# Attention and mixture-of-experts block: the turn of the probabilities waits row by row

## What was changed

The turns with j = 0 (steps 0 and 4) no longer wait once for all rows of their half. They transpose the four rows in the order 3, 2, 1, 0 (7, 6, 5, 4), which is the order in which they are normalised, and ahead of each transpose they wait for that row. Turns with j > 0 have no wait on `normed` any more (the turn with j = 0 of the same half runs ahead of them on the same engine), and take their blocks in descending order too. The wait for the bank stays.

```diff
             def turn(n, s):
                 u, j = STEPS[s]
-                pe.wait_ge(normed, BLOCKS * n + 4 * (u + 1))
                 pe.wait_ge(p_split, CREDIT + NSTEP * n + s - 1)
-                for i in range(max(j, 4 * u), 4 * (u + 1)):
+                for i in reversed(range(max(j, 4 * u), 4 * (u + 1))):
+                    if j == 0:
+                        pe.wait_ge(normed, BLOCKS * n + PLACE[i] + 1)
                     mm = pe.transpose(turned[s % 2][:, P * (i - 4 * u):P * (i - 4 * u + 1)],
                                       probs[:, PROB_AT[i] + P * j:PROB_AT[i] + P * (j + 1)], eye[:])
                 mm.then_inc(p_turned, 1)
```

## What the kernel has to compute

```python
q = (x @ Wq + bq).reshape(Bsz, Tlen, NUM_HEADS, HEAD_DIM)
...
scores = jnp.einsum('bhqd,bkd->bhqk', q, k) * scale
scores = jnp.where(causal[None, None, :, :], scores, jnp.finfo(scores.dtype).min)
probs = jax.nn.softmax(scores, axis=-1)
attn = jnp.einsum('bhqk,bkd->bhqd', probs, v)
...
return out @ Wo
```

## Baseline

| | |
|---|---|
| median of 3 runs | 1077.75 us (1075.74 to 1080.69) |
| the profiled execution | 1075.74 us, span 1073.9 us |
| PE, TensorE matmul | 1023.5 us busy, 95% |
| DVE, VectorE | 801.8 us, 75% |
| ACT, ScalarE | 653.3 us, 61% |
| POOL, GpSimd | 564.9 us, 53% |
| turns, L1255 on PE | 1152 matmuls, 186.7 us busy, idle before 16.8 us, of it 15.0 us for POOL probs L439 |
| first and last turn start | 31.3 and 704.1 us |

### Profiler output for the unedited kernel

One profiled execution on the slowest core, in us unless ns is written; L12 is line 12 of the kernel. 1 busy time (PEld: TensorE's weight loads), 2 busy tenths in 40 slices (PEclk: granted clock), 3 DMA queues, 4 the chain that ended last, 5 costly groups with the idle time before them and its releaser, 6 DMA issues.

```text
span 1073.9 us, 20814 instructions
## 1 busy us (share of the span) xinstructions
PE 1023.5 (95%) x5556; PEld 860.8 (80%) x5556; DVE 801.8 (75%) x2027; ACT 653.3 (61%) x1330; POOL 564.9 (53%) x636
## 2 busy tenths in 40 slices
PE   5999999999999999999999999988999999999997
PEld 4888888888888888888888888767877777777886
DVE  6787886778777687787777877868687677777664
ACT  2676675566767467676556766656565565556554
POOL 3655554555555455555355555426655555555654
PEclk9999999999999999999999999999999999999999
DMA  7100000000000000000000000000000000000000
GB/s 247 40 1 0 0 0 1 1 0 0 0 0 0 0 0 0 0 0 0 0 1 1 0 0 0 21 1 1 4 7 11 1 10 10 0 10 2 10 11 11
DMA packets 12902, 10.75 MB, mean 10 GB/s; under 512 B 2080, under 2 KB 11968, under 8 KB 12480
## 3 DMA queue, kind: packets, MB, share of 16 engines
q1 hardware_dynamic: 12864, 10.30, 3.1%
HBM read 8.20 MB, written 2.10 MB: 10 GB/s over the span
## 4 chain that ended last, share of the span: by engine, by line
PE 68%; DVE 14%; issue 7%; POOL 7%; ACT 2%; DVEq 1%; POOLq 0%; DMA 0%; SPq 0%; ACTq 0%
PE mixed L344 18%; PE turned L1255 11%; PE scores L344 9%; PE turned L344 7%; PE project L344 5%; POOL probs L439 5%; PE scores L1245 5%; PE scores L1247 5%; PE scores L1246 4%; DVE probs L609 3%; DVE probs L930 2%; DVE pT_hl L620 2%; PE scores L1415 2%; POOL pT_hl L538 1%; DVE probs L934 1%
## 5 line engine op out<-in xcount | busy, mean ns | idle before, releaser
L1023 ACT ACTIVATE pT_hl<-turned 128x512 fp32r<-128x512 f32 (+3 forms) x384 | 187.1, 488 | 162.1 <-PE turned L1255 148.7
L620 DVE TENSOR_TENSOR pT_hl<-turned,pT_hl 128x512 fp32r<-128x512 f32 (+3 forms) x384 | 212.8, 556 | 80.2 <-ACT pT_hl L1023 77.1
L344 PE MATMUL mixed<-pT_hl,v_hl 128*128 128x512 f32 (+3 forms) x1152 | 269.1, 358 | 0.5 <-DVE pT_hl L620 0.4
L538 POOL TENSOR_TENSOR pT_hl<-probs,pT_hl 128x512 fp32r<-128x512 f32 x136 | 176.0, 1295 | 147.1 <-ACT pT_hl L1134 146.8
L439 POOL TENSOR_SCALAR probs<-probs,rtotal 128x512 f32<-128x512 f32 (+7 forms) x256 | 190.0, 752 | 82.2 <-DVE rtotal L614 82.1
L1255 PE MATMUL turned<-eye,probs 128*128 128x128 f32 x1152 | 186.7, 275 | 16.8 <-POOL probs L439 15.0
L344 PEld LDWEIGHTS mixed<-pT_hl,v_hl 128*128 128x128 f32 x1152 | 186.3, 190 | 20.2 <-DVE pT_hl L620 0.7
L1255 PEld LDWEIGHTS turned<-eye,probs 128*128 128x128 f32 x1152 | 140.3, 141 | 56.8 <-issue 25.8
L1015 ACT ACTIVATE probs<-probs,nmax 128x512 f32<-128x512 f32 (+6 forms) x224 | 160.6, 717 | 30.8 <-DVE nmax L609 27.4
L609 DVE CUSTOM_DVE_ANT_0 probs<-scores,mask_row 128x512 f32<-128x512 f32 (+6 forms) x224 | 152.6, 684 | 17.3 <-PE scores L1247 14.3
L930 DVE SCALAR_TENSOR_TENSOR probs<-scores,b,probs 128x512 f32<-128x512 f32 x128 | 95.8, 748 | 81.7 <-PE scores L344 70.9
(11 more groups left out here) (148 smaller groups left out, 1429.4 us busy)
## 6 DMA issues: line engine op xcount, KB each, us to landing
out_dram<-x SPq DMA_DIRECT2D x8, 256.0 KB, 2.3
x<-in_L_attn_x_dram SPq DMA_DIRECT2D x3, 512.0 KB, 7.6
w<-in_L_ffn_Wg_dram SPq DMA_DIRECT2D x1, 1024.0 KB, 6.6
w<-in_L_ffn_Wu_dram SPq DMA_DIRECT2D x1, 1024.0 KB, 7.0
w<-in_L_ffn_Wd_dram SPq DMA_DIRECT2D x1, 1024.0 KB, 4.8
x<-in_L_attn_x_dram SPq DMA_DIRECT2D x2, 256.0 KB, 3.3
peT<-in_pe_dram SPq DMA_DIRECT2D x1, 512.0 KB, 3.9
w<-in_L_attn_Wo_dram SPq DMA_DIRECT2D x1, 512.0 KB, 6.4
```

What stands on the lines that cost most here:

```text
L344: mm = pe.matmul(to, left[a], right[c], start=first and n == 0, stop=last and n == 2)
L538: pool.tensor_tensor(act_hl[:, LO, z, :], hf[:, r, :], f32(act_hl[:, HI, z, :]), ALU.subtract)\
L620: dve.tensor_tensor(pT_hl[:, LO, s % RING, at], turned[s % 2][:, at], f32(pT_hl[:, HI, s % RING, at]), ALU.subtract).then_inc(p_split, 1)
L1023: act.activation(pT_hl[:, HI, s % RING, at], turned[s % 2][:, at], ACT.Copy).then_inc(p_high, 1)
```

## Expected

TensorE, busy 95% of the span, was taken as the bound. Three transposes under the wait put 32 x 0.33 = 10.6 us on the path, of which 8 to 9.6 us would last: 1068.5 us, range 1065 to 1073.

## Measured

Faster: a run takes 1.1% less time than it did.

| | before | after |
|---|---|---|
| median | 1077.73 us (1075.74 to 1080.69, 4 runs) | 1065.84 us (1064.59 to 1066.83, 4 runs) |
| profiled execution, span | 1073.9 us | 1064.0 us |
| PE busy | 1023.5 us, 95% | 1024.7 us, 96% |
| POOL busy | 564.9 us | 563.3 us |

The ratio is 0.9886, with a 95% interval of [0.9865, 0.9908]: 11.9 us faster, and by the interval between 9.9 and 14.5 us. TensorE does the same 5556 matmuls in about the same busy time (1.2 us more); what went is idle time.

The account below looks back on a forecast made before the run.

Parts of the forecast that it names:

- The place and the path: Turn opening each head's second half: TensorE idles 0.47 us for GpSimd's normalisation; 0.33 us of that is on the path.
- The size of three transposes: Turn opening the second half: three of four transposes, 0.11 us each, 0.33 us, fit in the 0.47 us idle time.
- What VectorE would take back: After that turn VectorE's low part precedes TensorE's turn into the same bank; only 0.25 to 0.3 us per head passes.
- the wait itself stays: Turn opening the second half: TensorE's wait for GpSimd's normalisation remains, only shortened by the transposes put into it.
- The way to the other side: Six new waits per head between transposes, 0.12 us each: 23 us lost against 10.6, for 1090 us; chance of slower 0.03.

## Review

### Why the prediction was right, and where it was short

The cause of the gain, 1077.73 to 1065.84 us, is that three of the four transposes of the turn that opens each head's second half now run while GpSimd still normalises the fourth row. TensorE's 15.0 us of idle time on that normalisation (32 heads, 0.47 us each) fell to 0.3 us, with 9.4 us left at the weight load of the fourth transpose. With the change in that turn alone the kernel took 1066.61 us. With all the changed kernel's waits, but the row that is normalised last transposed first, so that nothing fits under the wait, it took 1076.75 us. With one and two transposes under the wait it took 1072.66 and 1070.43 us.

- *The place and the path.* The forecast put the wait at this turn alone, saw that row 5 was ready before TensorE went idle, and took the whole path from there to the next head as TensorE's. That held: a head took 19.04 us instead of 19.37, 0.33 less. The wait has only shrunk, as the forecast said it would. The first matmul of the next scores starts 0.14 us after the end of the fourth row's normalisation, where it was 0.54.
- *The size of three transposes.* Forecast 0.33 us per head at 0.11 each. Between the kernel before with its two waits swapped and the changed one, the distance from the scores ahead of the turn to those behind it fell from 1.14 to 0.80 us: 0.34.
- *What VectorE would take back.* The forecast let only 0.25 to 0.3 of 0.33 us pass, since VectorE's low part sets the next turn into the same bank. Between the same two kernels a head fell from 19.30 to 19.04 us: 0.26. That turn came 0.06 us later after the scores (1.92 against 1.86 us in the kernel before), and with VectorE's maximum moved out of the way it came at 1.87.
- *The term that was left out.* The forecast had "the wait itself stays", with its 0.12 us from the end of the normalisation to the first transpose. In the changed kernel the last transpose's weights load 0.06 us after it (96.26 to 96.32). In the compiled kernel before, the wait for the rows sat on a register operation ahead of the first weight load, in the changed kernel on the weight load itself. The kernel before with only its two waits swapped, which moves the rows' wait onto the load, took 1076.16 us (ratio 0.9982 [0.9969, 0.9994]) and 19.30 instead of 19.37 us per head. So the head gained this 0.07 us besides the 0.26 of the transposes, 0.33 together.
- *The sum.* 0.33 x 32 = 10.6 us. From the first transpose to the last the traces have 672.8 and 662.1 us, 10.7 less. The spans differ by 9.9 us. The changed kernel's first transpose came 0.4 us earlier, although TensorE's first wait for a load took 6.3 us instead of 5.3; the granted clock from 15 to 31 us was 0.89 of full speed and not 0.79. Behind the last transpose, where nothing was changed, it took 1.3 us longer. The medians differ by 11.9; the ratio's interval reaches down to 9.9. The forecast of 1068.5 us, 9.2 us below, was short by 2.7, of which the term that was left out makes 0.07 x 32 = 2.2 us.
- *The way to the other side*, six new waits per head at 0.12 us each, did not happen. The three transposes ahead of the wait took 0.33 us in the chain, 0.11 each as without waits, and the first half's turn, with three such waits between its transposes, took 0.59 us as before. With the same waits but the late row first, a head took 19.32 us, against 19.30 in the kernel with only its two waits swapped: at most 0.03 us for all six.

The Trainium skill states in "TensorE: Matmul & The Clock Gate", section "Part 2: What happens when you issue a matmul", that TensorE can pull weight loads ahead of matmuls in flight while the matmuls keep their order. The changed kernel's trace agrees: the first of the turn's loads starts at 95.62, while the last score matmul (95.61, 0.34 us long) is running, and the transposes follow from 95.80.

### What to carry to other kernels

Where an engine waits for several pieces that arrive one by one, take them in the order of arrival, each behind its own wait. The gain is the work that fits between the arrival of the last piece but one and the last, so long as the engine is idle there and sets the pace behind it. Then look at the next wait after it: here, by one trace of each kernel, the third transpose gave 0.11 us at the turn and 0.03 us per head, since VectorE's queue came up. The medians (1070.43 us with two transposes under the wait, 1066.61 us with three) do not confirm so small a step. Where two waits stand ahead of one instruction, the one that is really waited for goes last, next to the instruction: here that alone was 0.07 us per head.

### What the runs showed of the hardware

- With the wait on a register operation ahead of the turn's first weight load, that load started 0.12 us after GpSimd's end; with the wait on the load itself it started 0.05 to 0.06 us after it.
- Transposes that are queued with a wait each still run at 0.11 us each when the waits are already met and TensorE has other work ahead of them. Where they follow a late wait at once, the turn took 0.44 us with a wait for each and 0.41 us with one wait for all.
- In the kernel before, the second transpose of the turn that follows the idle time started 0.16 us after the first, the others 0.11 us after each other.
- The granted TensorE clock explains part of the difference between single runs. The kernel with two transposes under the wait had five runs at a mean clock of 0.990 to 0.994, with 1068.71 to 1071.15 us, and one at 0.996 with 1065.57 us; in that one's trace the clock was 1.00 (2.4 GHz) from 15 to 31 us, where the kernel before had 0.79. But four runs of the kernel before, all at 0.997, took 1074.33 to 1078.50 us.
